# Layernormed blocks transposed by DMA, with the start, blocks 2 to 4 and the end respaced

### What does this kernel compute?

```python
xn = layernorm(x)                                  # [4096, 1024] per core
q, k = xn @ Wq + bq, xn @ Wk + bk
q_w = softmax_over_tokens((q @ Wqa + bqa) / 8)     # 16 heads of 64
pooled_q = sum_over_tokens(q_w * q)                # one row of 1024
qk = k * pooled_q
k_w = softmax_over_tokens((qk @ Wka + bka) / 8)
pooled_k = sum_over_tokens(k_w * qk)
s = (pooled_k * q) @ Wt + bt + q
y = relu(xn @ W_fc.T) ** 2 @ W_proj.T              # 1024 -> 4096 -> 1024
g = silu(spike_count(y) / 5)                       # 5 steps; = count of y > TAUS[k], k = 0..4
out = x + s * g
```

### Which lines change?

From block 4 on, xn no longer goes through TensorE and ScalarE. GpSimd stores XT token by row (`xt_store`), ScalarE's queue issues a transposing DMA from that scratch into XNP (`turn`), and GpSimd stores XNP (`xn_store`). The blocks come seven slots apart, from slot 82. The scores of q come four slots apart instead of five, from slot 118. The first block's 20 spike operations are spread from 20 slots over 30, tiles 2 and 3 first. At the start TensorE waits for the identity alone ahead of its transposes, and the second store of ScalarE is issued at j = 6 instead of j = 2. At the end, the last two tiles are compared with the five thresholds separately, three on VectorE and two on GpSimd, TensorE adds the five results, ScalarE takes silu from PSUM by halves, the bias row is added by a matmul, and the output is stored by halves.

```diff
 def prep_slot(m):
-    return 66 + 9 * (m - 4)
+    return 82 + 7 * (m - 4)
-WK0 = 86
-QSC0 = 112
-SQ0 = 192
+WK0 = 82
+QSC0 = 118
+SQ0 = QSC0 + 63
-TR_AT = {prep_slot(m) + 5 + cp: (m, cp) for m in range(4, NB) for cp in range(4)}
-STORE_AT = {prep_slot(m) + 9: m for m in range(4, NB)}
+TURN_AT = {prep_slot(m) + 7: m for m in range(4, NB)}
+XT_STORE_AT = {prep_slot(m) + 4: m for m in range(4, NB)}
+XN_STORE_AT = {prep_slot(m) + 11: m for m in range(4, NB)}
+FIRST_ORDER = (2, 3, 0, 1)
+SPIKE1_AT = {G0 + 2 + i + i // 2: i for i in range(20)}
+CNT1_AT = {G0 + 4 + (5 * p + 4) * 3 // 2: p for p in range(4)}
-QSC_AT = {QSC0 + 5 * m: m for m in range(NB)}
+QSC_AT = {QSC0 + 4 * m: m for m in range(NB)}
...
-            def prep_store(m):
-                po.wait_ge(sem["trev"], 4 * m + 4)
+            def xt_store(m):
                 po.wait_ge(sem["norm"], 2 * m + 2)
                 if m > 4:
+                    po.wait_ge(sem["st_xt"], 16 * (m - 4))
+                po.dma_start(xtm_rows(m), XT[:].rearrange("p (t d) -> p t d", t=2)).then_inc(sem["st_xt"], 16)
+            def xn_store(m):
+                po.wait_ge(sem["tp"], 16 * (m - 3))
+                if m > 4:
                     po.wait_ge(sem["st_xn"], 16 * (m - 4))
-                    po.wait_ge(sem["st_xt"], 16 * (m - 4))
-                po.dma_start(xtm_d[m], XT[:]).then_inc(sem["st_xt"], 16)
                 po.dma_start(xn_d[m], xn_out(m)).then_inc(sem["st_xn"], 16)
...
+            def turn(m):
+                ac.wait_ge(sem["st_xt"], 16 * (m - 3))
+                if m == 4:
+                    ac.wait_ge(sem["st_fn"], 16 * 4)
+                    ac.wait_ge(sem["wcast"], NPIECE)
+                else:
                     ac.wait_ge(sem["st_xn"], 16 * (m - 4))
+                ac.dma_start_transpose(XNP[:].rearrange("p (c t) -> p c t", c=CH),
+                                       xtm_d[2 * m:2 * m + 2].rearrange("t p d -> (t p) d")).then_inc(sem["tp"], 16)
...
-            pe.wait_ge(sem["lc"], 64)
-            pe.wait_ge(sem["bias"], 5)
+            pe.wait_ge(sem["li"], 16)
...
-                if j == 2:
+                if j == 6:
                     first_store(1)
...
 # the end, GpSimd
+            for t in (30, 31):
+                ...
+                for k in (3, 4):
+                    po.tensor_scalar(ind(t, k), YS[:, (t - 30) * 1024:(t - 29) * 1024], TAUS[k], None,
+                                     ALU.is_gt).then_inc(sem["ind_p"], 1)
+            po.wait_ge(sem["tmul"], 2)
+            po.wait_ge(sem["xf0"], 16 * (NT // 2))
+            po.tensor_tensor(x_slot(30), x_slot(30), gate(30), ALU.add).then_inc(sem["tadd_p"], 1)
 # the end, TensorE
+            def count_sum(t):
+                for k in range(5):
+                    ...
+                    for nh in range(2):
+                        ins = pe.matmul(PS[2 * (t - 30) + nh][:], I128[:], ind(t, k)[:, nh * 512:(nh + 1) * 512],
+                                        start=(k == 0), stop=(k == 4))
 # the end, ScalarE
-            silu(30)
-            silu(31)
+            for t in (30, 31):
+                ac.wait_ge(sem["fadd"], t - 1)
+                for nh in range(2):
+                    ac.wait_ge(sem["csum"], 2 * (t - 30) + nh + 1)
+                    ac.activation(gate(t)[:, nh * 512:(nh + 1) * 512], PS[2 * (t - 30) + nh][:], AF.Silu,
+                                  scale=0.2).then_inc(sem["tsilu"], 1)
 # the end, VectorE
-            for i in range(6):
-                spike(NB - 1, i)
-            final_mul(60)
-            final_mul(61)
-            final_add(30)
-            for i in range(6, 10):
-                spike(NB - 1, i)
-            final_mul(62)
-            final_mul(63)
-            final_add(31)
+            for t in (30, 31):
+                ...
+                for k in range(3):
+                    ve.tensor_scalar(ind(t, k), YS[:, (t - 30) * 1024:(t - 29) * 1024], TAUS[k], None,
+                                     ALU.is_gt).then_inc(sem["ind_d"], 1)
+            for t in (30, 31):
+                for nh in range(2):
+                    ve.wait_ge(sem["fmm"], 2 * t + nh + 1)
+                    ve.wait_ge(sem["tsilu"], 2 * (t - 30) + nh + 1)
+                    g = gate(t)[:, nh * 512:(nh + 1) * 512]
+                    ve.tensor_mul(g, PS[6 + nh if t == 30 else 4 + nh][:], g).then_inc(sem["tmul"], 1)
+            ...
+                ve.tensor_add(xt, gate(31)[:, nh * 512:(nh + 1) * 512], xt).then_inc(sem["tadd_d"], 1)
```

More of the change, by code:

```diff
@@ L76 @@
 SILU_AT = {final_slot(2 * t) - (2 if t < 28 else 3): t for t in range(30)}
-DMA_SEMS = (["lc", "x0", "x1", "x2", "x3"] + [f"w{i}" for i in range(NSTG)]
+DMA_SEMS = (["li", "lc", "tp", "x0", "x1", "x2", "x3"] + [f"w{i}" for i in range(NSTG)]
             + ["lw0", "lw1", "lw2", "lq", "le", "lk0", "lk1", "lwt", "lf0", "lf1", "st_fn", "st_ft", "st_xn", "st_xt"]
             + [f"lp{i}" for i in range(6)]
-            + ["st_cnt0", "st_cnt1", "xf0", "xf1", "cr0", "cr1", "lx0", "lx1", "so0", "so1"])
+            + ["st_cnt0", "st_cnt1", "xf0", "xf1", "cr0", "cr1", "lx0", "lx1", "so0", "so1", "sot"])
 ENG_SEMS = ["wcast", "bias", "bn", "rstd", "norm", "tr", "trev", "wqc", "qsc", "qsev", "ksc", "ksev", "pool",
             "hmm", "relu", "sqr", "ymm", "y0", "yev_a", "yev_d", "spk", "pkw", "mmu", "mev", "cbm", "cbev", "pet", "dvt", "act",
-            "fmm", "fsum", "fsilu", "fmul", "fadd"]
+            "crow", "ind_d", "ind_p", "csum", "tsilu", "tmul", "tadd_d", "tadd_p", "fmm", "fsum", "fsilu", "fmul", "fadd"]
 def counts(names):
@@ L117, in build_nc @@
     xn_d = nc.dram_tensor("xn_scratch", [NB, 128, CH * T0], BF16, kind="Internal")
-    xtm_d = nc.dram_tensor("xtm_scratch", [NB, 128, 2 * D], BF16, kind="Internal")
+    xtm_d = nc.dram_tensor("xtm_scratch", [NT, 128, D], BF16, kind="Internal")
     cnt_d = nc.dram_tensor("cnt_scratch", [NT, 128, D], BF16, kind="Internal")
@@ L180, in build_nc, with ind @@
         FT = HR[:, 6144:8192].bitcast(F32)
+        CROW2 = XNF[0:1, 0:1024]
+        def ind(t, k):
+            i = 5 * (t - 30) + k
+            return AB1[:, i * 1024:(i + 1) * 1024]
         XTM = [XT[:, 0:1024], XT[:, 1024:2048], XNP[:, 0:1024], XNP[:, 1024:2048],
@@ L211, in xt_slot, with xtm_rows @@
             return (XNP if gt // 2 == 1 else XT)[:, (gt % 2) * 1024:(gt % 2) * 1024 + 1024]
+        def xtm_rows(m):
+            return xtm_d[2 * m:2 * m + 2].rearrange("t p d -> p t d")
         def xnf(b):
@@ L259, in load_xtm @@
                         sp.wait_ge(sem["qsc"], NB)
-                        sp.wait_ge(sem["tr"], 4 * NB)
                     else:
@@ L265, in load_xtm @@
                     sp.wait_ge(sem["pool"], n - 5)
-                sp.dma_start(XTM[i], xtm_d[t // 2][:, (t % 2) * 1024:(t % 2) * 1024 + 1024]).then_inc(
+                sp.dma_start(XTM[i], xtm_d[t]).then_inc(
                     sem[f"lp{i}"], 16)
@@ L271, in sync_prog @@
                 if gt == 1:
-                    sp.dma_start(I128[:], I128_d.ap()).then_inc(sem["lc"], 16)
+                    sp.dma_start(I128[:], I128_d.ap()).then_inc(sem["li"], 16)
             for i in range(32):
@@ L357, in sync_prog @@
                 load_final(sp, t)
+            for nh in range(2):
+                sp.wait_ge(sem["tadd_p"], 1)
+                sp.dma_start(out_d[30 * 128:31 * 128, nh * 512:(nh + 1) * 512],
+                             x_slot(30)[:, nh * 512:(nh + 1) * 512]).then_inc(sem["sot"], 16)
+            for nh in range(2):
+                sp.wait_ge(sem["tadd_d"], nh + 1)
+                sp.dma_start(out_d[31 * 128:32 * 128, nh * 512:(nh + 1) * 512],
+                             x_slot(31)[:, nh * 512:(nh + 1) * 512]).then_inc(sem["sot"], 16)
+            sp.wait_ge(sem["sot"], 64)
         def load_final(sp, t):
@@ L370, in load_final @@
                     sp.wait_ge(sem["fsilu"], t - 1)
-                sp.wait_ge(sem[f"st_cnt{t % 2}"], 16 * (t // 2 + 1))
+                sp.wait_ge(sem[f"st_cnt{t % 2}"], 16 * max(t // 2 + 1, 2))
                 sp.dma_start(final_cnt(t), cnt_d[t]).then_inc(sem[f"cr{t % 2}"], 16)
@@ L382, in pool_prog, with first_cnt_store @@
         def pool_prog(po):
-            def prep_store(m):
-                po.wait_ge(sem["trev"], 4 * m + 4)
+            def xt_store(m):
                 po.wait_ge(sem["norm"], 2 * m + 2)
                 if m > 4:
+                    po.wait_ge(sem["st_xt"], 16 * (m - 4))
[3 more added lines that the diff above has]
+                if m > 4:
                     po.wait_ge(sem["st_xn"], 16 * (m - 4))
-                    po.wait_ge(sem["st_xt"], 16 * (m - 4))
-                po.dma_start(xtm_d[m], XT[:]).then_inc(sem["st_xt"], 16)
                 po.dma_start(xn_d[m], xn_out(m)).then_inc(sem["st_xn"], 16)
+            def first_cnt_store(p):
+                t = FIRST_ORDER[p]
+                po.wait_ge(sem["spk"], 5 * (p + 1))
+                po.dma_start(cnt_d[t], cnt_slot(t)).then_inc(sem[f"st_cnt{t % 2}"], 16)
```

(117 more changed lines are left out.)

### What does the profiler show before the change?

The page is one execution under the profiler, slowest core; times in us unless marked ns, Lnnn a source line. Parts: engine busy times, 40 slices in busy tenths (PEclk is TensorE's granted clock), DMA queues, the critical chain, the costliest instruction groups (busy, mean ns, idle before and its releaser), DMA issues.

```text
span 1194.7 us, 23951 instructions; the slowest of 8 cores (1186.7 to 1194.7 us)
## 1 busy us (share of the span) xinstructions
PE 1104.8 (92%) x8171; PEld 708.4 (59%) x8314; DVE 638.3 (53%) x1121; ACT 301.9 (25%) x714; POOL 133.5 (11%) x166
## 2 busy tenths in 40 slices
PE   1999988879999999999999999999999999999990
PEld 1444455646666667656767766777655555556650
DVE  3561087445765444473534365432576776956635
ACT  2330032323333221212121212223322222222210
POOL 2455521220000000000000000000000000000000
PEclk9999998989999999999999999999999999999995
DMA  8999863555464425201444401210354554554020
GB/s 264 305 318 319 278 185 135 194 185 191 171 214 136 152 65 172 98 19 53 156 130 133 151 10 45 98 46 1 124 203 177 198 209 167 195 195 159 1 72 35
DMA packets 55080, 177.94 MB, mean 149 GB/s; under 512 B 6562, under 2 KB 6690, under 8 KB 54450
## 3 DMA queue, kind: packets, MB, share of 16 engines
q1 hardware_dynamic: 43666, 136.02, 35.2%
q0 software_dynamic: 10144, 36.18, 7.6%
q10 hardware_dynamic: 1152, 4.19, 0.9%
HBM read 136.00 MB, written 40.37 MB: 148 GB/s over the span
## 4 chain that ended last, share of the span: by engine, by line
PE 78%; DMA 13%; DVE 3%; issue 2%; POOL 1%; SPq 1%; ACT 0%; DVEq 0%; POOLq 0%; ACTq 0%
PE PS L503 29%; PE PS L491 29%; PE PS L636 9%; DMA AB<-Wfc 6%; PE PS L475 5%; DMA XS<-WqkT 3%; PE PS L607 2%; DMA XS<-xn_scratch 2%; DMA XS<-Wproj 1%; PE PS L530 1%; PE PS L573 1%; DMA xtm_scratch<-XT 1%; DVE CNT L904 1%; PE PS L592 1%; DVE SMF L844 1%
## 5 line engine op out<-in xcount | busy, mean ns | idle before, releaser
L491 PE MATMUL PS<-XNF,AB 128*128 128x256 bf16 x3584 | 467.2, 274 | 1.6 <-ACT RBH L816 1.6
L503 PE MATMUL PS<-AB,RBH 128*128 128x512 bf16 x1685 | 442.4, 381 | 7.7 <-issue 0.9
L491 PEld LDWEIGHTS PS<-XNF,AB 128*128 128x128 bf16 x3584 | 352.2, 98 | 138.4 <-issue 4.9
L1033 DVE TENSOR_TENSOR RBH<-RBH 128x256 bf16<-128x256 f32 x448 | 191.5, 428 | 375.8 <-ACT RBH L816 370.5
L816 ACT ACTIVATE RBH<-PS 128x256 f32<-128x256 f32 x448 | 172.0, 385 | 677.3 <-PE PS L491 657.0
L503 PEld LDWEIGHTS PS<-AB,RBH 128*128 128x128 bf16 x1792 | 162.2, 98 | 138.9 <-issue 15.0
L904 DVE SCALAR_TENSOR_TENSOR CNT<-YS,CNT 128x1024 bf16<-128x1024 f32 x112 | 136.4, 1218 | 0.7
L636 PE MATMUL PS<-HR 128*128 128x512 bf16 x482 | 114.6, 379 | 1.6
L636 PEld LDWEIGHTS PS<-HR 128*128 128x128 bf16 x512 | 50.1, 98 | 47.2
L394 POOL DMA_DIRECT2D cnt_scratch<-CNT x26 | 14.6, 562 | 493.4 <-DVE CNT L904 479.7
L464 PE MATMUL PS<-XNF,AB 128*128 128x512 bf16 x256 | 61.3, 396 | 5.7 <-ACT RBH L801 3.1
(11 more groups left out here) (116 smaller groups left out, 604.6 us busy)
## 6 DMA issues: line engine op xcount, KB each, us to landing
X<-x SPq DMA_DIRECT2D x62, 512.0 KB, 3.7
AB<-Wfc SPq DMA_DIRECT2D x32, 512.0 KB, 14.9
out<-X POOLq DMA_DIRECT2D x32, 512.0 KB, 2.9
XS<-xn_scratch SPq DMA_DIRECT2D x24, 512.0 KB, 3.8
HR<-xn_scratch SPq DMA_DIRECT2D x16, 512.0 KB, 4.6
XNF<-xn_scratch SPq DMA_DIRECT2D x14, 512.0 KB, 5.1
cnt_scratch<-CNT POOLq DMA_DIRECT2D x26, 256.0 KB, 3.6
HR<-cnt_scratch SPq DMA_DIRECT2D x26, 256.0 KB, 4.4
```

What stands on the lines that cost most here:

```text
L491: ins = pe.matmul(PS[4 + j % 2][:, 0:256], fc_cols(j, c), xnf(b)[:, c * 256:(c + 1) * 256], start=(c == 0), stop=(c == 7))
L503: ins = pe.matmul(PS[2 * t + nh][:], h2[:, t * 128:(t + 1) * 128], AB2[:, j * 1024 + nh * 512:j * 1024 + (nh + 1) * 512], start=(j == 0), ...
L1033: ve.tensor_mul(h2_slot(g), rr, rr).then_inc(sem["sqr"], 1)
```

### How fast was the old version?

| | |
|---|---|
| median of 3 runs | 1195.12 us |
| the profiled execution, its time / its span | 1196.3 us / 1194.7 us |
| busy, share of the span: PE, DVE, ACT, POOL | 92%, 53%, 25%, 11% |
| chain that ended last | PE 78%, DMA 13%, DVE 3% |
| window 60 to 90 us and 90 to 120 us | DMA share 0.99 and 1.00, 319 GB/s |
| windows 150:180, 180:210, 210:240, 240:300 us | PE busy 26.58, 25.78, 26.97, 50.31 us; granted clock 0.94, 0.89, 1.00, 0.91 |
| window 400 to 600 us | PE busy 197.40 us, granted clock 1.00 |
| DMA issues, median to landing | XS<-xn_scratch 3.8 us, cnt_scratch<-CNT 3.6 us |

### What was predicted before the run?

TensorE was taken to set the time from about 150 to 1160 us; 1195 - 10.6 (transposes) - 14 (waits, clock) - 11 (end) - 2.5 (beginning) is about 1157, plus 4 for new waits: 1161 us, 1147 to 1188 in 8 of 10 cases.

### What happened to the run time?

Slower: a run takes 3.9% more time than it did.

The changed kernel took 1242.63 us (median; before 1195.76 us in the runs beside it), a ratio of 1.039 with the 95% interval 1.0369 to 1.041. The profiled execution's slowest core spans 1241.4 us against 1194.7.

A forecast was written before the change was run, and what follows sets the result against it.

The forecast's parts named there:

- its strongest way to a slower time: DMA transposes hold ScalarE 7 us a block, relu comes late, TensorE stands 4.5 us in 12 blocks: 1211 us; slower 0.07.
- I count on about 14 of these 24 us: TensorE's stage: of 9.4 us XT waits, 7.4 us xn waits and perhaps 7 us slow clock, about 14 us saved.
- 4 us for new waits: Added to the forecast time for new waits on the DMA transposes: 4 us, from about 1157 to 1161 us.
- its transposes (10.6 us): 48 groups of four transposes, 0.22 us each, leave TensorE: about 10.6 us saved.
- The end: After VectorE begins evacuating the last block, the last store is issued near 1173 instead of 1184.81 us, 11 us earlier.
- The beginning: TensorE's first matmul can start some 6 us earlier, but weights arrive at DMA share 0.99 to 1.00: 2 to 3 us gained.
- the compares: In the new end: six compares of 0.7 us on VectorE, four on GpSimd beside them.

### Why was the prediction wrong?

The prediction was 1161 us, range 1147 to 1188; measured were 1242.63 us against 1195.76 before. The main cause: in the preparation of blocks 4 to 15 two engines that work through their programs in order, the synchronous queue that issues the loads and ScalarE, were made to stand at waits, and TensorE, which sets the time there, waited behind them. With both causes undone, and all else of the change kept, the kernel took 1170.52 us, 72.1 us less.

| | loads of x as in the change | loads of x three slots later |
|---|---|---|
| DMA transposes, seven-slot spacing | 1242.63 us | 1206.78 us |
| TensorE's transposes, seven-slot spacing | 1225.91 us | 1170.52 us |
| DMA transposes, nine-slot spacing | 1209.09 us | not run |
| TensorE's transposes, nine-slot spacing | 1191.57 us | not run |

- *The larger cause, the synchronous queue, was not in the prediction.* With blocks seven slots apart, the load of the next block's x stands two slots ahead of the norm that frees its buffer (with nine slots the two stand level), and the loads of xn and of WqkT behind it go out late and in a burst. Moving only that load three slots later in the program took about 36 us off with DMA transposes and 55.4 us with TensorE's; TensorE's waits for xn fell from 31.6 to 1.5 us and from 30.5 to 1.6 us. With it moved, the seven-slot spacing took 21 us less than the nine-slot one with the loads where they were (1170.52 against 1191.57, TensorE's transposes in both); since the moved load was not run at nine slots, how much of this is the spacing is not shown.
- *The second cause was in the prediction, as its strongest way to a slower time: ScalarE held at the DMA transposes.* It reckoned 4.5 us of TensorE in each of 12 blocks and 1211 us. Undoing the transposes alone gave back 16.7 us at the seven-slot spacing (1242.63 to 1225.91) and 17.5 at the nine-slot one (1209.09 to 1191.57). With the loads of x moved it is worth 36 us (1206.78 against 1170.52). Both undone give 72.1 us, more than the 53 us that the two parts give one by one: as long as the loads of xn came late, ScalarE stood ahead of a relu at 5 of the 12 transposes, 42.2 us, and with the loads moved at all 12, 81.2 us.
- *The failed step of the sum is "I count on about 14 of these 24 us" together with 4 us for new waits:* the 24 us were TensorE's waits for VectorE and for xn and the time at a lower clock, and the new spacing was to take away more than half of them. The stretch from slot 64 to slot 168 was to lose its transposes (10.6 us) and some waits; it grew from 225.1 to 280.7 us. On the slowest core TensorE's waits between 150 and 450 us rose from 22 to 56 us. Waits +34 and transposes -10.6 leave some 32 us of the 55.6; I put this down to the clock, an estimate by remainder: the granted clock was 0.82 there against 0.97, and the four matmuls after a 9.06 us wait ran at 1.2 GHz (0.50 of full speed from 301 to 306 us), 1.87 us instead of 1.03. Part of that slow clock on this core is another level, 0.81, at which TensorE also stood while it was busy throughout (333 to 339 us). Core 4 did not show it: there the stretch took 280.9 us, the waits came to 69 us and the clock to 0.88, and the same sum leaves some 19 us. By this estimate a wait costs more than its own length.
- *The DMA transposes were not free.* The reasoning priced what left TensorE; for what came in its place it had 4 us of new waits in all, and 7 us a block of ScalarE only in the case to which it gave a chance of 0.07. One such transpose takes ScalarE 1.36 to 4.51 us to issue (median 2.04 of 12), where a plain store of 512 KB takes GpSimd 0.54 to 0.73 us. The Trainium skill's page "DMA: Bandwidth & Descriptors", section "Issuing engines are not separate DMA queues", says that the sequencer time of starting a DMA is usually small relative to the DMA itself; this trace disagrees for the transpose, whose median landing is 4.7 us. The store that ScalarE waits for had changed too: with its scratch laid out token by row, the store of XT landed in a median of 7.2 us, and of 6.8 to 7.8 us in every experiment, against 3.3 us before. No run put that layout back, so what it cost stays open.
- *The end:* forecast 11 us, measured 9.8 (36.0 us from slot 511 to the end became 26.2), and that it came so near is luck. The 11 us were for an earlier last issue of a store; from VectorE's first evacuation to that issue it took 16.9 us instead of 22.6, only 5.7 us less. The other 4.1 us lie behind the last issue (9.9 us before, 5.7 after), where the sum had no term; what shortened it was not tried by itself. The term that was wrong is the compares: I took GpSimd's to run beside VectorE's without setting the end, but one takes 3.08 us (the median of four) on GpSimd and 0.69 us in the old tail on VectorE, and TensorE waits for GpSimd's last one. VectorE's six took 6.76 us, not 4.2: those that ran beside GpSimd's took up to 1.51 us. The Trainium skill's "GPSIMD Engine Reference", section 4.1, calls one-input work on GpSimd roughly line-rate; a cast of this size does take 1.04 us here, the compare does not.
- *The beginning:* forecast 2 to 3 us, measured none: slot 64 begins at 152.9 us against 152.5. TensorE's first matmul starts at 14.00 us instead of 22.19, but the output part of blocks 0 and 1 starts at 96.49 us instead of 96.37. On core 4, as in the kernel before, the chain that ends last there goes through the loads of W_fc, which fits the DMA share of 1.00 between 30 and 90 us; on the slowest core it goes through two stores of the first blocks, issued by ScalarE, which took 13.15 and 11.34 us to land.

### What carries over to other kernels?

When a schedule is respaced, write down for each in-order queue which wait now stands ahead of which work: a prefetch that cannot go yet blocks every load behind it, and one moved load was worth 36 to 55 us here. Don't put a DMA that waits for another DMA into the program of an engine that feeds the bottleneck. Price a wait of TensorE with the slow clock that follows it, and test two suspected causes together as well as singly, since here one hid part of the other.

### What did the runs show of the hardware?

- The compare with a constant of a 128x1024 f32 tile into bf16 took 2.77 to 3.39 us on GpSimd, a cast of a tile of that size and type 1.04 us (median of 32). On VectorE the same compare took 0.68 to 0.69 us in the kernel before and 0.68 to 1.51 us beside GpSimd's.
- TensorE's granted clock did not rise above 0.81 on cores 2 and 3 of the changed kernel from about 260 to 415 us, while cores 0 and 1 of the same die came back to 1.00 between their waits and never stood at 0.81 (each core's time is counted from its own first instruction). Core 3 of the changed kernel (columns as in the windows above), first after a wait, then on:

```profile
327.00:330.00 3.00, 3.00 (x12) 1.61 (x11) 2.06 (x4) 1.46 (x3) 0.00 (x0) 0.50 0.32 124
330.00:333.00 3.00, 3.00 (x18) 1.89 (x17) 2.01 (x6) 0.77 (x3) 0.00 (x0) 0.75 0.86 175
333.00:336.00 3.00, 3.00 (x34) 2.11 (x33) 2.71 (x6) 1.03 (x4) 0.00 (x0) 0.81 0.00 0
336.00:339.00 3.00, 3.00 (x22) 1.73 (x19) 1.31 (x3) 0.62 (x2) 0.87 (x2) 0.81 0.60 172
```

At 0.50 that is the 1.2 GHz level; 0.81 is neither that nor 2.4 GHz. Core 2 shows 0.81 from 327 to 339 us too; core 1 shows 1.00 from 330 to 339 us. The Trainium skill's "TensorE: Matmul & The Clock Gate", "Peak-current limiter" under "Seeing it yourself", gives a third state of 13/16 (81.2%) and says that it takes the whole die; the number agrees, the whole die does not. Core 4 ends at the same time (1241.2 us) with a mean clock of 0.88 between 150 and 450 us, without this level and with more waiting, so this level is not what made the kernel slow.
